# A two-layer graph network: node chunks 0 to 6 over 24 quads each, layer 0's late node passes after its last sums, and a phase barrier without POOL's drain

**Profile.** One profiled execution on the slowest core, in us unless ns is written; L12 is line 12 of the kernel. 1 busy time (PEld: TensorE's weight loads), 2 busy tenths in 40 slices (PEclk: granted clock), 3 DMA queues, 4 the chain that ended last, 5 costly groups with the idle time before them and its releaser, 6 DMA issues.

```text
span 4018.7 us, 131881 instructions
## 1 busy us (share of the span) xinstructions
PE 3416.8 (85%) x44688; PEld 2648.7 (66%) x44688; DVE 2533.9 (63%) x7141; ACT 951.7 (24%) x2801; POOL 2970.0 (74%) x3149
## 2 busy tenths in 40 slices
PE   7888888888899999999967777777777888888887
PEld 6666666666677777777756655555556666666666
DVE  5666666666566666666546655556665777766766
ACT  2222222222133332332321111111111222222222
POOL 6777777777777777777657777777777777777775
PEclk8999999999999999999978899999989998998998
DMA  6333333333334444434323333333333334333333
GB/s 203 89 88 88 88 87 87 88 87 88 99 104 119 115 108 118 117 106 118 103 79 86 86 86 86 86 86 86 86 86 96 106 104 109 106 102 109 108 100 97
DMA packets 323639, 400.91 MB, mean 100 GB/s; under 512 B 100794, under 2 KB 264142, under 8 KB 323294
## 3 DMA queue, kind: packets, MB, share of 16 engines
q0 software_dynamic: 151376, 260.30, 24.6%
q1 hardware_dynamic: 171712, 139.33, 12.1%
q10 hardware_dynamic: 462, 0.15, 0.0%
HBM read 315.02 MB, written 82.80 MB: 99 GB/s over the span
## 4 chain that ended last, share of the span: by engine, by line
POOL 42%; issue 25%; PE 22%; DMA 5%; DVE 4%; ACT 1%; POOLq 1%; SPq 0%; DVEq 0%; ACTq 0%
POOL work L676 42%; PE ps L743 9%; PE ps L704 4%; DMA work<-table,work 4%; PE ps L749 2%; PE ps L1118 1%; PE ps L690 1%; PE ps L1099 1%; DVE work L831 1%; PE ps L1115 1%; DVE work L827 1%; PE ps L1120 1%; DVE work L852 1%; DMA work<-x_t 1%; DVE work L829 1%
## 5 line engine op out<-in xcount | busy, mean ns | idle before, releaser
L676 POOL DMA_INDIRECT work<-table,work x3126 | 2956.6, 946 | 1002.6 <-issue 928.2
L743 PE MATMUL ps<-work 128*48 128x96 f32 (+3 forms) x31260 | 1578.2, 256 | 539.6 <-DVE work L831 530.9
L743 PEld LDWEIGHTS ps<-work 128*48 128x48 f32 x31260 | 1500.9, 130 | 742.0 <-issue 625.1
L852 DVE SCALAR_TENSOR_TENSOR work<-ps,dst_win,y_all 128x192 f32<-128x192 f32 x3126 | 1085.3, 409 | 433.6 <-PE ps L704 417.4
L704 PEld LDWEIGHTS ps<-w2s,work 100*128 100x128 f32 (+1 forms) x6256 | 758.5, 192 | 350.4 <-issue 346.7
L704 PE MATMUL ps<-w2s,work 100*128 100x192 f32 (+1 forms) x6256 | 985.5, 349 | 1.1 <-ACT work L698 1.1
L826 DVE TENSOR_TENSOR work<-ps,work 128x256 f32<-128x256 f32 (+1 forms) x782 | 329.1, 421 | 945.7 <-DMA work<-table,work 945.0
L787 ACT ACTIVATE work<-ps 128x224 f32<-128x224 f32 x782 | 278.7, 356 | 2026.7 <-PE ps L749 1933.9
L749 PE MATMUL ps<-work 112*48 112x224 f32 x3120 | 581.9, 373 | 0.0
L698 ACT ACTIVATE work<-ps 100x512 f32<-100x512 f32 (+1 forms) x782 | 382.3, 489 | 221.5 <-PE ps L690 188.3
L827 DVE TENSOR_TENSOR work<-ps,work 128x384 f32<-128x384 f32 (+1 forms) x782 | 428.0, 547 | 0.0
(11 more groups left out here) (119 smaller groups left out, 898.7 us busy)
## 6 DMA issues: line engine op xcount, KB each, us to landing
acc<-work SPq DMA_DIRECT2D x1564, 42.0 KB
work<-table,work POOLq DMA_INDIRECT x3126
work<-acc SPq DMA_DIRECT2D x30, 672.0 KB
attr_sb<-attr SPq DMA_DIRECT2D x392, 24.0 KB
attr_sb<-attr SPq DMA_DIRECT2D x392, 16.0 KB
table<-x_all POOLq DMA_DIRECT2D x16, 240.0 KB, 4.3
x_all<-x_rows SPq DMA_DIRECT2D x15, 240.0 KB
table<-work SPq DMA_DIRECT2D x15, 240.0 KB
```

The source lines that it names most:

```text
L676: pool.indirect_dma_start(gath[:, QT * j + q, :], None, table[l], bass.IndirectOffsetOnAxis(ap=src_i[:, j // 2, QT * (j % 2) + q:QT * (j % ...
L743: ins = nc.tensor.matmul(ps_acc[h * HALF:h * HALF + WIN, c:c + w], onehot[:, b, q, a * WIN:(a + 1) * WIN], m, start=q == 0 and c == 0, sto ...
L852: v.scalar_tensor_tensor(onehot[:, b, q, :].rearrange("p (a w) -> p a w", a=4), ps_iota[b].unsqueeze(1).to_broadcast([P, 4, WIN]), dst_win ...
```

**Starting point.**

| what | value |
|---|---|
| time, median of 3 runs | 4015.85 us (4013.63 to 4019.36) |
| the profiled execution's own time | 4020.58 us |
| its span in the profile | 4018.7 us |
| POOL busy, gathers (L676) | 2970.0 us, 3126 of 946 ns |
| PE busy | 3416.8 us (85%) |
| DVE busy | 2533.9 us (63%) |
| ACT busy | 951.7 us (24%) |
| chain that ended last, by engine | POOL 42%, issue 25%, PE 22%, DMA 5%, DVE 4% |

**Reference program.**

```python
x = layernorm(x + L0(x, node_vec1, src, dst, edge_attr_4, edge_attr_12))
x = layernorm(x + L1(x, node_vec1, edge_attr_4, edge_attr_8, src, dst))

# L0 (L1 is alike, with 8 edge features and a rotation by a per-node angle at the end)
h0, h1 = lin1(x0) * z, lin1(x1) * z            # per node: the table that the edges read
w = silu(edge_features @ W_fc1) @ W_fc2        # per edge: 192 weights
e0, e1 = h0[edge_src], h1[edge_src]            # gather
m = [w0*e0*y0, w3*(e1.y1), w1*e0*y1, w2*e1*y0] # message, 384 numbers
n = segment_sum(m, edge_dst, N)                # scatter by destination
return c_s * (x @ W_sc * z) + c_x * (n @ W_l2 * z)
```

**Modification.** Chunks 0 to 6 start at quad 124 and take 24 quads each, with a hook on every second quad; from quad 292 on twelve quads make a chunk, as before. In layer 0 the transposition (`turns`) of tile 45 moves from the tenth to the thirteenth of the 15 last quads, and the rest of PEN's passes and the last passes of the chunk before it move from the quads into `last`, behind the last sums; some of them get PSUM banks of their own. A square root on a constant column is added on ACT in the fourteenth of these quads. SP starts its bulk loads after the zeroing of `acc`'s tails and waits for the zeroing only ahead of chunk 0. POOL increments the phase barrier's semaphore without a drain.

```diff
-FIRST = 208
+WIDE = 7
+WIDE_FIRST = 124
+FIRST = WIDE_FIRST + 2 * STEPS * WIDE - STEPS * WIDE
@@ phase_barrier(eng, dma_only=False)
-            eng.drain().then_inc(phase_end, 1)
+            if dma_only:
+                eng.sem_inc(phase_end, 1)
+            else:
+                eng.drain().then_inc(phase_end, 1)
@@ layers_program (POOL alone has no node program)
-            phase_barrier(eng)
+            phase_barrier(eng, not node)
@@ quads
+            def wide_steps(c):
+                for j in range(2 * STEPS):
+                    step(WIDE_FIRST // QT + c * (2 * STEPS // QT) + j // QT, j % QT)
+                    if j % 2 == 0:
+                        hook(c, j // 2)
-            steps_of(0)
-            with eng.Fori(1, LOOPED) as c:
+            wide_steps(0)
+            with eng.Fori(1, WIDE) as c:
+                wide_steps(c)
+            with eng.Fori(WIDE, LOOPED) as c:
                 steps_of(c)
@@ late_loads: the zeroing ahead of y_all and src_all; edge_sp
-                for z in zeroed:
-                    sp.wait_ge(z, 16)
@@ node_sp: loads
-                if l == 1 and isinstance(c, int) and c == 0:
-                    sp.wait_ge(nodes[0].xt_stored, 32 * NC)
+                if isinstance(c, int) and c == 0:
+                    sp.wait_ge(zeroed[l], 16)
+                    if l == 1:
+                        sp.wait_ge(nodes[0].xt_stored, 32 * NC)
@@ node_sp: late, last
-                elif l == 0 and j == LEFT - 1:
-                    turned_store(LOOPED, CH)
                 load_acc(END, 2)
                 if l == 0:
+                    turned_store(LOOPED, CH)
                     table_store(LOOPED, CH)
@@ banks
-            return ps[:, 2 + i, :] if is_chunk(c, END) else ps_node
+            return ps[:, 2 + i, :] if is_chunk(c, END) or l == 0 and is_chunk(c, PEN) else ps_node
-            return ps[:, 4, :] if is_chunk(c, END) else ps_node
+            return ps[:, 4, :] if is_chunk(c, LOOPED, PEN) else ps_node
-            return ps[:, 5, :] if is_chunk(c, END) else ps_node
+            return ps[:, 5, :] if is_chunk(c, LOOPED, PEN) else ps[:, 0, :] if is_chunk(c, END) else ps_node
@@ node_pe, layer 0: late
-                    if j == LATE + 1:
+                    if j == LATE + 4:
                         pe.wait_ge(s.mid_in, IN_INC * (PEN + 1))
                         pe.wait_ge(s.pre, at)
                         turns(PEN, 0)
-                    elif j == LATE + 2:
-                        lin(PEN, 0)
...
-                    elif j == LATE + 5:
-                        pe.wait_ge(s.pre, at + 2)
-                        xturn(LOOPED, CH)
-                    elif j == LATE + 6:
-                        rows(LOOPED, CH)
@@ node_pe, layer 0: last
-                    pe.wait_ge(s.tab, PEN)
-                    xturn(PEN, 2)
-                    rows(PEN, 2)
+                    lin(PEN, 0)
+                    xturn(LOOPED, CH)
+                    turns(PEN, 1)
+                    rows(LOOPED, CH)
+                    lin(PEN, 1)
...
                 for i in range(2):
+                    if l == 0:
+                        pe.wait_ge(s.pre, at + i + 1)
                     lin(END, i)
                 if l == 0:
+                    xturn(PEN, 2)
+                    pe.wait_ge(s.tab, PEN)
+                    rows(PEN, 2)
                     xturn(END, 2)
                     rows(END, 2)
@@ node_act, layer 0: late, last
-                    if j == LATE + 2:
+                    if j == LATE + 5:
                         mid_copy(PEN, 0)
-                    elif j == LATE + 4:
-                        mid_copy(PEN, 1)
-                    elif j == LATE + 6:
-                        xt_copy(LOOPED, CH)
-                        stats(PEN, 2)
+                        nc.scalar.activation(root_first[:, :], eps_col[:, :], ACT.Sqrt)
...
+                    xt_copy(LOOPED, CH)
+                    mid_copy(PEN, 1)
                     tab_copy(LOOPED, CH)
-                    xt_copy(PEN, 2)
-                    keep(PEN, 2)
-                    tab_copy(PEN, 2)
+                    stats(PEN, 2)
...
                     stats(END, 2)
-                    xt_copy(END, 2)
-                    tab_copy(END, 2)
-                    keep(END, 2)
+                    for c in (PEN, END):
+                        xt_copy(c, 2)
+                        tab_copy(c, 2)
+                    for c in (PEN, END):
+                        keep(c, 2)
@@ node_dve: layer 0's residual, mean and finish of PEN move from late to last
```

More of the change, by code:

```diff
@@ L53 @@
 BANK = 7
-assert ACC + S0 == 4 * P and STEPS < LEFT and FIRST % QT == 0 and TRASH >= N and N + WIN < NPAD and HT <= P
+assert ACC + S0 == 4 * P and STEPS < LEFT and FIRST % QT == 0 and WIDE_FIRST % QT == 0 and TRASH >= N and N + WIN < NPAD and HT <= P
 assert CH * (LOOPED + 1) + 4 == TILES and NC == END + 1 and CH * (SETS - 1) + 1 == TILES
@@ L132, in program @@
         attr = sb("attr_sb", [2 * V0, 2, QT * P])
+        root_first = sb("root_first", [P, 1])
         lim = sb("lim", [P, 8])
@@ L248, in program, with phase_barrier @@
         phases = {}
-        def phase_barrier(eng):
+        def phase_barrier(eng, dma_only=False):
             phases[eng] = phases.get(eng, 0) + 1
-            eng.drain().then_inc(phase_end, 1)
+            if dma_only:
+                eng.sem_inc(phase_end, 1)
+            else:
+                eng.drain().then_inc(phase_end, 1)
             eng.wait_ge(phase_end, 5 * phases[eng])
@@ L345, in quads @@
                 early(j)
-            with eng.Fori(1, FIRST // QT) as it:
+            with eng.Fori(1, WIDE_FIRST // QT) as it:
                 for j in range(QT):
                     step(it, j)
+            def wide_steps(c):
[3 more added lines that the diff above has]
+                        hook(c, j // 2)
             def steps_of(c):
@@ L435, in late_loads @@
         def late_loads(sp):
-            sp.dma_start(y_all[:, Y_FIRST:T, :], t["y"][:, Y_FIRST:T, :]).then_inc(y_rest, 16)
-            sp.dma_start(src_all[:, SRC_FIRST:T], t["src_pt"][:, SRC_FIRST:T]).then_inc(src_rest, 16)
             for l in range(2):
@@ L441, in late_loads @@
                              zeros[:, :].unsqueeze(1).to_broadcast([P, 2, ACC])).then_inc(zeroed[l], 16)
+            sp.dma_start(y_all[:, Y_FIRST:T, :], t["y"][:, Y_FIRST:T, :]).then_inc(y_rest, 16)
+            sp.dma_start(src_all[:, SRC_FIRST:T], t["src_pt"][:, SRC_FIRST:T]).then_inc(src_rest, 16)
         def pool_setup(pool):
@@ L533, in dve_windows @@
             v.tensor_scalar(due[:, PEN:END], base_f[:, at_pen:at_pen + 1], -1.0, float(first_tile(END) * P + WIN), mult, add)
-            link(v.tensor_tensor(due_all, due_all, base_f[:, FIRST:FIRST + STEPS * LOOPED + 1:STEPS], subtract))
+            v.tensor_tensor(due[:, 0:WIDE], due[:, 0:WIDE], base_f[:, WIDE_FIRST:WIDE_FIRST + 2 * STEPS * (WIDE - 1) + 1:2 * STEPS],
+                            subtract)
+            at_last = FIRST + STEPS * LOOPED
+            link(v.tensor_tensor(due[:, WIDE:LOOPED + 1], due[:, WIDE:LOOPED + 1],
+                                 base_f[:, FIRST + STEPS * WIDE:at_last + 1:STEPS], subtract))
             v.tensor_reduce(lim[:, 0:1], dst_win[:, :], AX_X, ALU.max)
@@ L991, in turn_bank, with lin_bank @@
             return ps[:, i, :] if is_chunk(c, END) else ps_node
-        def lin_bank(c, i):
-            return ps[:, 2 + i, :] if is_chunk(c, END) else ps_node
+        def lin_bank(l, c, i):
+            return ps[:, 2 + i, :] if is_chunk(c, END) or l == 0 and is_chunk(c, PEN) else ps_node
         def xturn_bank(c):
-            return ps[:, 4, :] if is_chunk(c, END) else ps_node
+            return ps[:, 4, :] if is_chunk(c, LOOPED, PEN) else ps_node
         def tab_bank(c):
-            return ps[:, 5, :] if is_chunk(c, END) else ps_node
+            return ps[:, 5, :] if is_chunk(c, LOOPED, PEN) else ps[:, 0, :] if is_chunk(c, END) else ps_node
         def node_sp(sp, l):
@@ L1113, in lin @@
                 at, cols = L["at"], L["cols"]
-                bank, m, xt_v = lin_bank(c, i), mid_t[:, i if is_chunk(c, END) else 0, :], buffers(c).xt_v
+                bank, m, xt_v = lin_bank(l, c, i), mid_t[:, i if is_chunk(c, END) else 0, :], buffers(c).xt_v
                 nc.tensor.matmul(bank[:, 0:FEAT], xt_v[:, i * P:(i + 1) * P], scvs[l][:, :], start=True, stop=False,
@@ L1152, in late @@
                         turns(PEN, 0)
-                    elif j == LATE + 2:
-                        lin(PEN, 0)
-                    elif j == LATE + 3:
-                        pe.wait_ge(s.pre, at + 1)
-                        turns(PEN, 1)
-                    elif j == LATE + 4:
-                        lin(PEN, 1)
-                    elif j == LATE + 5:
-                        pe.wait_ge(s.pre, at + 2)
-                        xturn(LOOPED, CH)
-                    elif j == LATE + 6:
-                        rows(LOOPED, CH)
                 elif j == LATE + 5:
```

(13 more changed lines are left out.)

**Estimate beforehand.** The prediction took POOL's gathers to set the pace. It summed 4.8 (turn) + 8 (last sums) + 2.5 (start) - 1.3 (table pass) = 14 us off 4015.85, so about 4002 us, range 3996 to 4010.

**Effect.** New time over old: 0.9973, so close to no change.

| | before | after |
|---|---|---|
| time, median of 9 runs | 4015.4 us (4012.69 to 4019.48) | 4004.85 us (4003.48 to 4007.63) |
| span of the profiled execution | 4018.7 us | 4002.8 us |

The ratio of after to before is 0.9973, 95% interval 0.9963 to 0.9982: the change saves 10.6 us (10.55 by the medians), or 0.27%.

What follows compares the result with a forecast made beforehand.

Steps and rivals of the forecast that it cites:

- POOL sets the pace, so the spread of chunks 0 to 6 brings nothing: Layer 0's node chunks: node work costs gathers no time, 1.247 us each, so spreading chunks 0 to 6 gains nothing.
- The turn of tile 45 three quads later takes away the hold of POOL, 4.8 us: End of layer 0: turning about 15 us later outlasts the tile's load; POOL's 5.10 us hold becomes 0.30, saving 4.8 us.
- The last sums leave POOL's last gather sooner, 8 us: End of layer 0: the 13.8 us from last gather's end to last sums' copy falls to about 6, saving 8 us.
- PEN's table pass ahead of END's costs 1.3 us: Wait for END's store and load after layer 0: 1.3 us charged as an allowance for PEN's table pass in front.
- The start gains 2.5 us without POOL's drain: Start: POOL's drain holds the chain 4.45 us, but the last table stores must land before a gather; 2.5 us saved.
- A loop body twice as long holds POOL at its loop turns, 4.8 us at each of twelve: Six wide loop turns a layer: instruction supply holds POOL 4.8 us each, 58 us more, 4060 us; chance of slower 0.05.

**Why the prediction was right, and where its sum was off.**

The forecast was 4002 us, 14 us off; measured were 4004.85 us, 10.6 us off. The direction and the place were right. The main cause of the gain is the end of layer 0, where layer 1's first gather waits for END's table rows: with only the late passes moved, the kernel took 0.997 of the time before, as the whole change did (0.9973); with only these put back, 1.0001. Inside it the largest share hangs on one pass, the turn (transposition) of tile 45, which stood where its load had not landed: putting it back alone took the ratio to 0.9992, so 7.6 of the 10.8 us of the ratio 0.9973, with intervals that touch.

**POOL sets the pace, so the spread of chunks 0 to 6 brings nothing.** Right that it brings nothing: the spread alone gave a ratio of 1.0007 (0.9997 to 1.0016), and the change without it 0.9963 (0.9948 to 0.9977). Both lean towards a small cost, which the intervals do not establish. That node work costs the gathers no time was read between 1500 and 1960 us; nearer its first chunk the kernel before held POOL for 1.25 and 0.67 us instead of 0.30 (at 1179.00 and 1189.37 us).

**The turn of tile 45 three quads later takes away the hold of POOL, 4.8 us.** Right in mechanism, read from one execution in size. With the turn alone put back, PE waited 3.91 us for the tile's load and the ratio rose from 0.9973 to 0.9992. The hold itself was 5.10 us in the traced execution of the kernel before, 6.79 with the spread alone, 2.20 with all late passes put back and 2.15 with the turn alone put back, so the hold alone is worth 1.9 to 6.5 us; 4.8 was one reading out of that span. It reads as the tail of a chain that varies: PE falls behind, and POOL, which may run up to three quads ahead, stands only for what this lead does not cover. What makes the hold differ between executions was not traced.

**The last sums leave POOL's last gather sooner, 8 us.** Right in size. From the start of the last gather to the copy of its sums it took 14.74, 14.73 and 14.74 us in the three kernels with the old placement (before, spread alone, late passes put back), and 6.83, 6.67, 7.65 and 6.44 us in the four profiles with the new one. This term is 7.1 to 8.3 us, the steadiest of the large ones. But the forecast laid all of it on the passes in front of the sums. With the turn alone put back it was 10.14 us, so of the 7.9 us between the kernels before and after 3.3 belong to the early turn's wait in PE, and some 4.6 to the other passes.

**PEN's table pass ahead of END's costs 1.3 us.** Not seen as a cost of its own. From the copy of the last sums to layer 1's first gather the old placement took 21.95 to 24.17 us and the new one 21.48 to 23.39 us.

**The start gains 2.5 us without POOL's drain.** Too much: 1.73 us in the traces, some 0.4 of it there before POOL's last table stores. The landing of the last table store, which the forecast named as the floor, now releases the first gather. Some of it is given back: POOL waits 0.84 us ahead of its 17th gather instead of the usual 0.30, so 1.2 us are left there. In the three kernels with the drain, the barrier and the bulk loads as before, the first gather came at 37.48 to 37.61 us and the 17th at 57.76 or 57.77; in the five without, at 35.14 to 36.00 and 55.82 to 57.28, so 0.5 to 1.9 us are left. No run undid the drain alone, so what it gives beside the new order of the bulk loads is not shown.

**A loop body twice as long holds POOL at its loop turns, 4.8 us at each of twelve.** Not so, and there are ten jumps back, five a layer. The wait exists, but in PE, and POOL passes over nearly all of it. In each of the five traced executions with the spread PE waited at every one of them, 1.65 to 3.48 us for nothing that the profile shows; the three executions with the short body have no such wait of 0.4 us or more between 700 and 3900 us. One of each layer, in the kernel after:

```profile
1146.57 1.76 PE L706 MATMUL ps<-attr_sb,w1s 12*100 12x512 f32 x4 [2.57 <-issue]
...
1157.65 0.94 POOL L692 DMA_INDIRECT work<-table,work  x1 [1.55 <-ACT work L790]
```

```profile
3247.47 0.66 PE L708 MATMUL ps<-attr_sb,w1s 8*64 8x256 f32 x8 [3.14 <-issue]
```

POOL came late behind one such wait in layer 0 of each execution, by 0.8 to 1.5 us, and behind none in layer 1.

Where the sum was off: it took each term from one trace, gave 2.5 us to the start, where 0.5 to 1.9 were left, put the spread at nothing, and split the end of layer 0 into 4.8 us for the turn and 8 for the other passes, where by the runs the turn carries the larger part. By the traces the terms are 7.1 to 8.3 us for the sums, 1.9 to 6.5 for the hold, 0.5 to 1.9 at the start and 0.8 to 1.5 lost to the spread, which gives 8.0 to 15.9 us; 10.6 were measured, with an interval of 7 to 15. What of the rest is the hold and what the spread, the times cannot tell.

**What to carry to other kernels.**

Where one layer's first load waits for the other's last store, look for work that sits in the last rounds of the loop and is not needed by the last store: put it behind the last sums, where the engines wait for a store and a load anyway. A transfer that an engine waits on inside a loop should be issued well ahead: one wait of 3.9 us, placed three rounds too early, cost PE a backlog that it did not lose before the end of the loop. And size a term that hangs on a backlog from several executions, for its visible end can vary threefold (2.15 to 6.79 us here) while the time from the last gather to the last sums varied by no more than some 1.2 us for either placement.

**What the runs showed of the hardware that was not expected.**

Here the longer loop body was fetched again on every pass of its loop. The page's instruction queues (packets, MB, share of the DMA engines), before and then after:

```profile
q8 instruction: 50, 0.82, 0.1%
q14 instruction: 39, 0.32, 0.0%
```

```profile
q8 instruction: 212, 3.47, 0.4%
q14 instruction: 169, 1.38, 0.1%
```

With twelve quads in the body the run moved 1.14 MB of instructions, with 24 quads 4.85 MB; the run without the spread was back at 0.82 and 0.32. By the traces the first of these queues fetched five to seven packets in every 60 us from 680 to 1,580 us in the kernel after, while the long loop ran; in the kernel before it fetched none from 1,208 to 1,935 us, while the short loop ran. The Trainium skill, in "Runtime: NRT & Kernel Launch", section "Instruction fetch mechanics", says that a taken branch whose target is not in the instruction window makes the engine wait for a fetch. The traces agree for the long body, where PE waited 1.65 to 3.48 us at all five jumps back of each layer; the short body, which jumps back more often, shows neither the traffic nor the wait. And such a wait of PE is not yet a cost: POOL's gathers, up to three quads ahead, came late behind one in ten of them.

PE's clock decides about 0.9 us of the end. END's passes in layer 0 began behind a wait for the load of `acc`, at a granted clock of 0.50, the level of 1.2 GHz, in the kernel before (2018 to 2024 us), and of 1.00, 2.4 GHz, in the first profile of the changed kernel (2004 to 2010 us); the same eight transposes took 1.97 and 1.09 us. Windows over all engines (PE, PEld, DVE, ACT and POOL busy, PEclk, DMA share, GB/s), before and then after:

```profile
2018.00:2024.00 6.00, 5.43 (x22) 5.20 (x22) 0.39 (x2) 1.19 (x2) 0.00 (x0) 0.50 0.21 64
```

```profile
2004.00:2010.00 6.00, 4.38 (x31) 3.90 (x31) 2.14 (x10) 1.52 (x5) 0.00 (x0) 1.00 0.19 58
```

In three of four profiles with the new placement they ran at 1.09 us, in all four with the early turn at 1.96 or 1.97 us. In the kernel after PE works through the moved passes until 2.43 us before END's load lands, but this does not settle the clock: the second profile of the same kernel, with a wait of 2.46 us there, is the one that ran them in 1.97 us.

The gathers' own pace differs between executions of the same work. From the first to the last of layer 1's 1,563 gathers it took 1952.36 us in the kernel after and 1957.04 us in the kernel with the turn alone put back, whose code for layer 1 is the same: 1.2499 and 1.2529 us a gather. Over 3,126 gathers that is some 9 us, nearly as much as the whole change saves, and it is why kernels of different sets are compared by ratios here. Executions of one kernel differ as much: with the late passes put back the traced one took 4014.14 us and the other nine 4023.01 to 4029.99, without the spread the traced one 4002.72 us and the other four 4008.90 to 4012.23. So these traces serve here for single waits and not for totals. What sets the pace of an execution was not found.
